# First batch reordered, Wk's first two chunks on ScalarE's queue, first wk_hi on VectorE

**Profile.** How to read it: one execution, slowest core, us unless ns; L and a number is a source line. 1 busy time by engine, 2 the same in 40 slices (tenths; PEclk the granted TensorE clock), 3 DMA queues, 4 the chain that set the end, 5 groups by cost and what they waited for, 6 DMA issues and landing times.

```text
span 1750.4 us, 28953 instructions
## 1 busy us (share of the span) xinstructions
PE 1743.9 (100%) x8932; PEld 1494.3 (85%) x8932; DVE 1386.9 (79%) x2737; ACT 798.1 (46%) x1408; POOL 1177.4 (67%) x1205
## 2 busy tenths in 40 slices
PE   9999999999999999999999999999999999999999
PEld 7788888888888888888888888888888888888888
DVE  7787887878877788878788778788787887887855
ACT  5544544444444445444444444444444544444432
POOL 4867667666776677666667766776666667667764
PEclk9999999999999999999999999999999999999999
DMA  7355545555455555455554555554555545555532
GB/s 248 65 129 121 108 111 123 125 137 97 106 125 123 129 121 99 117 124 123 133 104 104 126 124 130 114 104 118 124 123 130 110 101 125 124 133 103 109 78 73
DMA packets 843491, 206.55 MB, mean 118 GB/s; under 512 B 790863, under 2 KB 791119, under 8 KB 843365
## 3 DMA queue, kind: packets, MB, share of 16 engines
q1 hardware_dynamic: 777892, 196.80, 48.1%
q10 hardware_dynamic: 65472, 8.13, 2.8%
HBM read 73.75 MB, written 33.55 MB: 61 GB/s over the span
## 4 chain that ended last, share of the span: by engine, by line
PE 95%; DVE 1%; POOL 1%; DMA 1%; issue 1%; SPq 0%; ACT 0%; ACTq 0%; DVEq 0%; POOLq 0%
PE bank_gv L1187 13%; PE bank_gv L1188 13%; PE bank_gv L1189 13%; PE bank_af L1187 7%; PE bank_af L1188 7%; PE bank_af L1189 7%; PE bank_s L1188 6%; PE bank_s L1189 6%; PE bank_s L1187 6%; PE bank_s L1207 6%; PE bank_s L1206 6%; PE bank_s L1204 6%; DMA rows_blocks<-in_wkT 1%; POOL wf_lo L723 0%; POOL rows_blocks L741 0%
## 5 line engine op out<-in xcount | busy, mean ns | idle before, releaser
L664 POOL TENSOR_TENSOR xnT_lo<-xnT_lo,xnT_hi 128x512 fp32r<-128x512 f32 x124 | 155.9, 1289 | 156.9 <-DVE gT_lo L811 156.9
L467 ACT ACTIVATE row<-x_sb,offset,rstd 128x512 f32<-128x512 f32 x128 | 104.2, 814 | 302.8 <-POOL offset L685 302.8
L864 DVE TENSOR_TENSOR x_sb<-bank_s,x_sb 128x512 f32<-128x512 f32 x217 | 146.9, 688 | 96.2 <-PE bank_s L1207 94.8
L1187 PE MATMUL bank_gv<-wv_hi,ctx_hi 128*128 128x512 f32 x512 | 199.6, 390 | 0.7 <-issue 0.7
L1187 PE MATMUL bank_af<-v_hi,gT_hi 128*128 128x512 f32 x512 | 199.8, 390 | 0.4 <-DVE v_lo L811 0.4
L1187 PE MATMUL bank_gv<-xnT_hi,m_hi 128*128 128x512 f32 x512 | 199.8, 390 | 0.2 <-DVE gT_lo L1012 0.2
L1188 PE MATMUL bank_af<-v_lo,gT_hi 128*128 128x512 f32 x512 | 199.6, 390 | 0.0
L1187 PE MATMUL bank_s<-ctx_hi,gT_hi 128*128 128x512 f32 x512 | 199.3, 389 | 0.0
L1188 PE MATMUL bank_gv<-xnT_lo,m_hi 128*128 128x512 f32 x512 | 199.2, 389 | 0.0
L1189 PE MATMUL bank_gv<-wv_hi,ctx_lo 128*128 128x512 f32 x512 | 199.2, 389 | 0.0
L1189 PE MATMUL bank_af<-v_hi,gT_lo 128*128 128x512 f32 x512 | 199.2, 389 | 0.0
(11 more groups left out here) (176 smaller groups left out, 4692.7 us busy)
## 6 DMA issues: line engine op xcount, KB each, us to landing
x_sb<-in_x SPq DMA_DIRECT2D x128, 256.0 KB, 3.3
ctx_raw<-in_ctxT SPq DMA_DIRECT2D x32, 1024.0 KB, 5.6
out<-x_sb SPq DMA_DIRECT2D x127, 256.0 KB, 2.3
xnT_lo<-xn_blocks SPq DMA_DIRECT2D x496, 64.0 KB, 2.1
x1T_lo<-rows_blocks SPq DMA_DIRECT2D x496, 64.0 KB, 2.1
gT_lo<-rows_blocks SPq DMA_DIRECT2D x372, 64.0 KB, 2.1
gT_lo<-rows_blocks ACTq DMA_DIRECT2D x124, 64.0 KB, 2.2
x_sb<-in_wq SPq DMA_DIRECT2D x4, 256.0 KB, 4.6
```

Source lines behind the costliest of these rows:

```text
L467: act.activation(row[:, j % 2, :], x_sb[:, slot, j, :], ACT.Identity, bias=offset1[:, j:j + 1], scale=rstd1[:, j:j + 1]).then_inc(xn1_set, 1)
L664: pool.tensor_tensor(xnT_lo[:, c, :], full(xnT_lo[:, c, :]), full(xnT_hi[:, c, :]), ALU.subtract).then_inc(xnT_lo_set, 1)
L864: dve.tensor_tensor(y, halves(bank_), y, ALU.add).then_inc(f_taken, 1)
L1187: pe.matmul(bank_[:, :], l_hi, r_hi, start=(c == 0), stop=False)
```

**Timings so far.**

| | us |
|---|---|
| median of 3 runs | 1752.53 (1751.33 to 1752.82) |
| the profiled execution's own time | 1752.44 |
| its span in the trace | 1750.4 |
| TensorE (PE) busy | 1743.9 (100% of the span) |
| PEld, DVE, ACT, POOL busy | 1494.3, 1386.9, 798.1, 1177.4 |

**Computes.**

```python
def _xattn(query, key, value, Wq, bq, Wk, bk, Wv, bv):     # query = layernorm(x), key = value = ctx
    q = einsum('bnd,ed->bne', query, Wq) + bq
    k = einsum('bnd,ed->bne', key, Wk) + bk
    v = einsum('bnd,ed->bne', value, Wv) + bv
    attn = softmax(einsum('bqd,bkd->bqk', q, k), axis=-1)
    return einsum('bqk,bkd->bqd', attn, v)

def _ffn(h, W, b, lora_down, lora_up, down_aux, up_aux):   # h = layernorm(x)
    delta_w = up_aux @ (lora_up @ (lora_down @ down_aux))
    return einsum('bsi,oi->bso', h, W) + b + einsum('bsi,oi->bso', h, delta_w)

x = x + _xattn(layernorm(x), ctx, ctx, Wq, bq, Wk, bk, Wv, bv)   # x, ctx: 32 x 512 x 512, float32
x = x + _ffn(layernorm(x), W, b, lora_down, lora_up, down_aux, up_aux)
```

**Modification.** One warming product less. Wq and Wk get semaphores of their own. SyncE's order of loads is now wq0, wq1, x0, x1, wq2, wk2, x2, x3, bk, wq3, wk3; wk0 and wk1 are issued by ScalarE. The hi part of wk0 is made by DVE. In the first batch the stats of x, the hi and lo parts of M and of xn, the stats of the next x, `maximum(1)`, `probabilities(1)`, two lo parts of p, the last dot of the next x, and GpSimd's `add_bv`, lo parts of the weight sums and rstd of x1 change their places in the order of their engines. The last two transposes of x on TensorE follow the last step of M, the first two its third.

```diff
@@ -12,7 +12,7 @@
 P = 128
 Q = 32
 EPS = 1e-5
-WARMING_PRODUCTS = 9
+WARMING_PRODUCTS = 8
 
 
 def xattn_ffn_kernel(nc, x, ctxT, wq, wk, wkT, wvT, wT, bq, bk_column, bk, bv, b_ffn,
@@ -171,7 +171,8 @@
         bank_t_in, bank_t_out, bank_bk = bank_s[2], bank_s[1], bank_s[3]
 
 
-        wqk_in = [sem(f"wqk_in{c}") for c in range(NT)]
+        wq_in = [sem(f"wq_in{c}") for c in range(NT)]
+        wk_in = [sem(f"wk_in{c}") for c in range(NT)]
         wv_in = sem("wv_in")
         zeros_set = sem("zeros_set")
         warmed = sem("warmed")
@@ -185,6 +186,7 @@
         ones_set = sem("ones_set")
         u_summed = sem("u_summed")
         first_xn_set = [sem("first_xn_set0"), sem("first_xn_set2")]
+        first_wk_hi_set = sem("first_wk_hi_set")
         wqk_hi_set = sem("wqk_hi_set")
         wqk_lo_set = [sem(f"wqk_lo_set{e}") for e in range(NT)]
         m_done = sem("m_done")
@@ -319,9 +321,11 @@
             def load_x(b, slot, j):
                 sp.dma_start(x_sb[:, slot, j, :], x[b, tile(j), :]).then_inc(x_in[j], DMA)
 
-            def load_wqk(c):
-                sp.dma_start(wq_raw[:, c, :], wq[tile(c), :]).then_inc(wqk_in[c], DMA)
-                sp.dma_start(wk_raw[:, c, :], wk[tile(c), :]).then_inc(wqk_in[c], DMA)
+            def load_wq(c):
+                sp.dma_start(wq_raw[:, c, :], wq[tile(c), :]).then_inc(wq_in[c], DMA)
+
+            def load_wk(c):
+                sp.dma_start(wk_raw[:, c, :], wk[tile(c), :]).then_inc(wk_in[c], DMA)
 
             def load_ctx(b):
                 sp.dma_start(ctx_raw[:, :, :], ctxT[b].rearrange("(c p) s -> p c s", p=P)
@@ -333,13 +337,18 @@
                         to, blocks_ = block_move(blocks, whole, a, d)
                         sp.dma_start(to, blocks_).then_inc(landed, DMA)
 
-            load_wqk(0)
-            load_wqk(1)
-            for j in range(NT):
-                load_x(0, 0, j)
-            load_wqk(2)
+
+            load_wq(0)
+            load_wq(1)
+            load_x(0, 0, 0)
+            load_x(0, 0, 1)
+            load_wq(2)
+            load_wk(2)
+            load_x(0, 0, 2)
+            load_x(0, 0, 3)
             sp.dma_start(bk_col[:, :], bk_column).then_inc(bk_col_in, DMA)
-            load_wqk(3)
+            load_wq(3)
+            load_wk(3)
             sp.dma_start(ld3T_sb, lora_down3T).then_inc(lora_in, DMA)
             sp.dma_start(lu3_sb, lora_up3).then_inc(lora_in, DMA)
             sp.dma_start(down_sb, down_aux).then_inc(lora_in, DMA)
@@ -417,10 +426,15 @@
                 act.activation(row[:, 2 + j % 2, :], x_sb[:, slot, j, :], ACT.Identity, bias=offset[:, j:j + 1],
                                scale=rstd[:, j:j + 1]).then_inc(xn_set, 1)
 
+            for c in range(2):
+                act.dma_start(wk_raw[:, c, :], wk[tile(c), :]).then_inc(wk_in[c], DMA)
             for e in range(NT):
-                act.wait_ge(wqk_in[e], 2 * DMA)
+                act.wait_ge(wq_in[e], DMA)
                 act.activation(wq_hi[:, e, :], wq_raw[:, e, :], ACT.Identity).then_inc(wqk_hi_set, 1)
-                act.activation(wk_hi[:, e, :], wk_raw[:, e, :], ACT.Identity).then_inc(wqk_hi_set, 1)
+
+                if e > 0:
+                    act.wait_ge(wk_in[e], DMA)
+                    act.activation(wk_hi[:, e, :], wk_raw[:, e, :], ACT.Identity).then_inc(wqk_hi_set, 1)
 
             act.wait_ge(offset_set, 1)
             for j in range(2):
@@ -437,12 +451,12 @@
                 act.activation(xnT_hi[:, :, tile(j)], spread(bank_xnT[j]), ACT.Identity).then_inc(xnT_hi_set, 1)
 
             hi_of_m(0)
+            hi_of_m(1)
             first_hi_of_xn(0)
-            hi_of_m(1)
             first_hi_of_xn(1)
+            hi_of_m(2)
             first_hi_of_xn(2)
             first_hi_of_xn(3)
-            hi_of_m(2)
             hi_of_m(3)
             act.wait_ge(t_done, 1)
             act.activation(t_in, bank_t_in[0:STACK, :], ACT.Identity).then_inc(t_hi_set, 1)
@@ -540,15 +554,19 @@
                     hi_of_v(0)
                     probabilities(0)
                 if not last:
-                    for j in range(NT):
-                        norm_of_x(b + 1, next_slot, j)
+                    norm_of_x(b + 1, next_slot, 0)
+                    norm_of_x(b + 1, next_slot, 1)
+                    if first:
+                        probabilities(1)
+                    norm_of_x(b + 1, next_slot, 2)
+                    norm_of_x(b + 1, next_slot, 3)
                 if not first:
                     hi_of_v(0)
                     probabilities(0)
                 if not first:
                     hi_of_quarter(A11)
                     hi_of_quarter(A12)
-                probabilities(1)
+                    probabilities(1)
                 if not first:
                     hi_of_quarter(A22)
                 else:
@@ -716,12 +734,12 @@
                     pool.tensor_tensor(wf_lo[:, w, :, :], w_quarter(wfT_raw, rows, columns), full(wf_hi[:, w, :, :]),
                                        ALU.subtract).then_inc(wf_lo_set, 1)
 
-            def los_of_wf_sums():
+            def lo_of_wf_sum(n):
                 pool.wait_ge(wt_sum, 4)
-                for n, w in enumerate((T1, T2, T3, T4)):
-                    pool.wait_ge(wt_hi_set, n + 1)
-                    pool.tensor_tensor(wf_lo[:, w, :, :], wt_raw(n), full(wf_hi[:, w, :, :]), ALU.subtract
-                                       ).then_inc(wt_lo_set, 1)
+                pool.wait_ge(wt_hi_set, n + 1)
+                w = (T1, T2, T3, T4)[n]
+                pool.tensor_tensor(wf_lo[:, w, :, :], wt_raw(n), full(wf_hi[:, w, :, :]), ALU.subtract
+                                   ).then_inc(wt_lo_set, 1)
 
             def w12_of_sums():
                 pool.tensor_tensor(w12_raw, full(wf_lo[:, T1, :, :]), full(wf_hi[:, T1, :, :]), ALU.add
@@ -758,18 +776,18 @@
                     sums_of_wf()
                     los_of_wf()
                     pool.wait_ge(bias_in, 2 * DMA)
-                    add_bv(b, slot, 0)
-                    add_bv(b, slot, 1)
-                    los_of_wf_sums()
-                    add_bv(b, slot, 2)
-                    add_bv(b, slot, 3)
+                    for j in range(NT):
+                        add_bv(b, slot, j)
+                    for n in range(3):
+                        lo_of_wf_sum(n)
                     lo_of_xn(b + 1, 0)
+                    rstd_of_x1(b, 0)
+                    lo_of_wf_sum(3)
+                    rstd_of_x1(b, 1)
                     lo_of_xn(b + 1, 1)
-                    rstd_of_x1(b, 0)
                     lo_of_xn(b + 1, 2)
-                    rstd_of_x1(b, 1)
+                    rstd_of_x1(b, 2)
                     lo_of_xn(b + 1, 3)
-                    rstd_of_x1(b, 2)
                     q_dot_bk_of(b + 1, next_slot)
                     rstd_of_x1(b, 3)
                 else:
@@ -869,14 +887,20 @@
                 dve.tensor_tensor(x_sb[:, slot, j, :], bank_af[j % 2][:, :], x_sb[:, slot, j, :], ALU.add
                                   ).then_inc(y_set, 1)
 
+            dve.wait_ge(wk_in[0], DMA)
+            dve.tensor_copy(wk_hi[:, 0, :], wk_raw[:, 0, :]).then_inc(first_wk_hi_set, 1)
             for e in range(NT):
-                dve.wait_ge(wqk_hi_set, 2 * e + 1)
+                dve.wait_ge(wqk_hi_set, max(2 * e, 1))
                 lo_of(wq_lo[:, e, :], wq_raw[:, e, :], wq_hi[:, e, :], wqk_lo_set[e])
-                dve.wait_ge(wqk_hi_set, 2 * e + 2)
+                if e == 0:
+                    dve.wait_ge(first_wk_hi_set, 1)
+                else:
+                    dve.wait_ge(wqk_hi_set, 2 * e + 1)
                 lo_of(wk_lo[:, e, :], wk_raw[:, e, :], wk_hi[:, e, :], wqk_lo_set[e])
-                if e == 1:
-                    for j in range(NT):
-                        stats_of_x(0, 0, j)
+                if 1 <= e < 3:
+                    stats_of_x(0, 0, 2 * e - 2)
+                    stats_of_x(0, 0, 2 * e - 1)
+                if e == 2:
                     means_of_x(0)
 
             def sum_of_u(e):
@@ -906,12 +930,12 @@
                 lo_of(xnT_lo[:, :, tile(j)], spread(bank_xnT[j]), xnT_hi[:, :, tile(j)], xnT_lo_set)
 
             lo_of_m(0)
+            lo_of_m(1)
             first_lo_of_xn(0)
-            lo_of_m(1)
             first_lo_of_xn(1)
+            lo_of_m(2)
             first_lo_of_xn(2)
             first_lo_of_xn(3)
-            lo_of_m(2)
             lo_of_m(3)
             sum_of_u(1)
             for half in first_xn_set:
@@ -967,6 +991,12 @@
                 dve.wait_ge(pT_hi_set, j + 1)
                 lo_of(pT_lo[:, :, tile(j)], spread(bank_s[j]), pT_hi[:, :, tile(j)], pT_lo_set)
 
+            def first_dot(of, j):
+
+                if of == 1 and j == 0:
+                    dve.wait_ge(xn_turned, count(0, NT - 1))
+                dot_of_x(of, of, j, row[:, 2 + j % 2, :])
+
             def second_part(b, slot, first=False, last=False):
 
```

(34 more changed lines are left out.)

**Estimate beforehand.** It took TensorE's way to the second batch's fourth g product at 80.3 us as the bound. Gains of 0.75, perhaps 0.2 more, 0.8 and 0.5 made about 2.1 us: 1752.5 - 2.1 = 1750.4 us, range 1749.2 to 1751.8.

**After the run.** The edit hardly moved the run time (-0.17%).

With the change the kernel takes 1749.11 us (median of 15 runs, 1748.63 to 1749.89), beside 1752.25 us for the kernel before on the same chip (15 runs, 1751.33 to 1752.91): ratio 0.9983, 95% interval 0.9977 to 0.9990, so 3.1 us faster. The profiled execution took 1749.4 us, its span is 1747.5 us (1750.4 before).

The account below looks back on a forecast made before the run.

Parts of the forecast that it names:

- What bounds the kernel: TensorE waits for nothing behind 80.3 us, the second batch's fourth g product; only reaching that point sooner can pay.
- Three gaps: TensorE's waits before 35.51, 50.55 and 62.78 us, given as 0.9, 0.8 and 0.5 us; forecast gains 0.75, 0.8 and 0.5.
- three of the four bn_stats: Before 35.51 us lo_of_g(2) queues behind four bn_stats; v(0)'s last three products end near 37.6 instead of 38.35, 0.75 us gained.
- `maximum(1)` and `probabilities(1)` moved forward: Before 50.55 us TensorE lacks 0.8 us, as maximum(1) follows the turns of x; 0.8 us gained.
- the last lo part of v moved ahead of a dot product: Before 62.78 us TensorE lacks 0.5 us, the last v_lo standing behind a dot of 1.65 us; 0.5 us gained.
- the last xnT_lo just in time: GpSimd's last xnT_lo ends at 71.7 us instead of 72.8, when the last chunk of batch 1's first g product is due.
- a gap of 0.35 us: TensorE's gap before 80.30 us, where rstd, norm and turn of x1 come late; 0.2 us of it stays.
- TensorE's own earlier start: About 0.5 us sooner through Wk on ScalarE's queue, more at chunks 2 and 3; absorbed, as v(0) also needs wv_lo.
- comes with the same bytes ahead of it: wkT's transfer, ahead of wv_lo's four pieces ending at 36.85 us, has unchanged bytes ahead of it; no gain in the sum.
- perhaps 0.2 more if the transfers start denser: Possible extra gain of 0.2 us at v(0), beside the 0.75 us there.

**Why the prediction was right in direction and 1 us short.**

The forecast was 2.1 us faster, the result is 3.1 us. wkT is the transpose of Wk, which GpSimd multiplies with bq; "the landing of wkT" is the start of those products, which wait for that load. g, v and p are the steps of a batch, g(2) and v_lo(3) their chunks and lo parts, xnT_lo the lo part of the transposed next x, and wv_lo that of Wv.

**What bounds the kernel: right.** The forecast said that TensorE waits for nothing behind about 80 us, so that only the way there counts. The two traces stand 3.0 us apart at 80 us and 2.9 at the end of the span (1750.4 and 1747.5).

**The main cause of the measured 3.1 us is the new order of the first batch, 2.1 us; the second is an earlier landing of wkT.** The reordering alone, with the loads as before, made the kernel 2.2 us faster (1749.81 beside 1751.99 us, 95% interval of the ratio 0.9978 to 0.9996). In the traces it is worth 2.07 us: 0.63 us between the landing of wkT and the first scores, 1.44 us from there to the second batch's fourth g product, from which TensorE waits for nothing. The six other traces show the same two distances within 0.1 us, each by its order, but for the second of them with GpSimd's old order.

**Three gaps closed about as sized.** The forecast gave 0.75 us for three of the four bn_stats (the statistics of the next x) moved behind the lo part of g(2), limited by GpSimd's wv_lo; it was 0.63, and TensorE does wait for wv_lo, ahead of the last chunk of v(0). It gave 0.8 us for `maximum(1)` and `probabilities(1)` moved forward; the second transpose of p went from 1.57 to 2.37 us ahead of before, 0.80. It gave 0.5 us for the last lo part of v moved ahead of a dot product, and the product that needs it gained 0.53. The products right behind these two gaps gained a little more, so that the two brought 0.87 and 0.67 us. With the 0.10 us lost in the next step that makes the 1.44. The forecast's sum, 2.1 us, agrees with the 2.07 measured from the landing on, in part by luck: its terms were 0.12 too high, 0.07 and 0.17 too low, and it left out that loss.

**GpSimd's end of the first batch: the two places swapped.** The forecast had the last xnT_lo just in time, and of a gap of 0.35 us ahead of the second batch's g(3) it had 0.2 us left. TensorE in fact lost 0.48 us at xnT_lo (the product at 71.17 us stands 2.63 us ahead of before, its predecessors 3.11), since it arrived sooner than reckoned, and the gap at g(3) closed altogether. Together the two cost 0.1 us (3.11 ahead of them, 3.01 behind), where the forecast's two figures made a gain of 0.15 that its sum left out. With GpSimd's old order put back alone, the xnT_lo wait went, two waits for a lo part of g came, and the way from the scores was 0.50 us longer: the new order was worth having.

**TensorE's own earlier start is absorbed: right; its source: wrong.** Whether M, the product of Wq and Wk that TensorE forms first, began at 4.7 or at 5.3 us, the scores began 18.62 to 18.68 us behind the landing of wkT in all five kernels with the new order. The 1.0 us that TensorE was ahead at the first g came to nothing by itself. But the forecast put about 0.5 us of this start down to Wk on ScalarE's queue. With the queue alone changed M began at 5.28 us (5.32 before), and with all of Wk on SyncE's queue and the rest of the change in place at 4.72. So it comes from the rest of the first stage: one warming product less, the first hi part of Wk on VectorE, the separate semaphores. Which of them was not tried.

**The step that failed: wkT "comes with the same bytes ahead of it", so "perhaps 0.2 more if the transfers start denser", and nothing in the sum.** In the two traces GpSimd's products on wkT began at 19.07 and 18.13 us, 0.94 sooner, and as everything up to steady state hangs on that landing, it was passed on whole: with only the part of the change ahead of g, wkT came 1.44 us sooner and the second batch's g(3) 1.40. Bytes ahead in the queue were the wrong measure, as the DMAs' rate is not constant. With one queue its lowest half-microsecond slice between 3.5 and 5 us was 176 to 221 GB/s; with Wk's first two chunks on ScalarE's queue the three slices held 307 to 406. A shallower dip follows there at 5.5 us (217 to 316 GB/s), but the lead stays: by 6 us 1.14 to 1.18 MB had moved with one queue and 1.31 to 1.42 MB with two. The mean lead of 0.21 MB is worth 0.5 us at the later 390 GB/s (an estimate). Over all traces the landing was at 18.72 us on average with one queue (19.07, 18.39, 18.70) and at 17.95 with two (18.13, 17.63, 17.60, 17.69, 18.71), 0.77 us apart with a scatter of 0.7 to 1.1 us inside each group. The 18.71 is of an execution 1.2 us slower than its kernel's median; the typical landings, estimated from the medians, are 18.3 to 18.9 us with one queue and 17.5 to 17.8 with two.

The times say about the same: with all of Wk back on SyncE's queue the whole change brought 2.3 us and not 3.1; the queue alone brought 0.4 us, the queue on top of the reordering 2.6. That the queue is the cause of the landing's share is well supported, not settled: each of these steps is smaller than the interval of its ratio (1.6 us to either side). Why one queue leaves the dip was not tried. With two engines issuing, six loads had been started by 2.2 us, with one four, and nothing here tells this apart from an effect of the queue itself.

The Trainium skill, "DMA: Bandwidth & Descriptors", section "Issuing engines are not separate DMA queues", holds that transfers issued by several engines run on the same 16 DMA engines and that this only saves the issuing sequencer's time. The traces agree in that the rate under way is the same, 414 GB/s at its highest with one queue and 418 with two; what the second queue changed was the start, where SyncE also reached wkT's issue at 9.06 us instead of 9.64.

The Trainium skill's "SBUF — State Buffer", section "SBUF: two separate sides", says that a DVE instruction with two SBUF inputs and a GpSimd one that reads SBUF exclude each other for a whole instruction. The dots, which have two such inputs, fit that: 0.69 us while GpSimd was idle (37.45 us in the trace before), 1.65 us beside its chain (58.43 us). In the trace before this dot stood ahead of the last lo part of v; in the trace after it stands behind it, the lo part waits only for ScalarE's hi part, and the gap is gone. The move was not tried apart from the rest of the reordering.

**What to carry to other kernels.**

Find the one arrival on which the first steady stretch hangs and measure every start as a distance from it; here one distance fell from 19.3 to 18.65 us by order alone and was blind to everything TensorE did sooner. When an engine with a fixed order makes pieces for TensorE and other work, put the piece in front and the statistics and dots behind it. A load's landing isn't given by its place in the queue: read the rate slice by slice, and where it dips while only one engine issues, try letting an idle one issue some of the first loads.

**What the runs showed of the hardware that was not expected.**

The landing of a transfer scattered by 0.7 to 1.1 us between traces at nearly the same issue times: with the loads of before, the products on wkT began at 19.07 and 18.39 us (both issued at 9.64 us), and with ScalarE issuing two chunks at 17.60 to 18.71 (issued at 8.91 to 9.07). The scatter goes with a second dip of the DMAs' rate: between 12 and 14 us the DMAs moved 0.49 MB in the two traces with the latest landings of the two groups, and 0.56 to 0.62 MB in the other six; what causes it stays open. Since everything behind it hangs on that landing, this moves the whole kernel; for a difference of 1 us, one trace on either side is not enough.

The DMAs' rate in the first microseconds depends on who issues: 287, 229 and 193 GB/s in the slices from 3.5 to 5 us with SyncE alone, 406, 389 and 340 where nothing but the issue of two of the 256 KB loads was moved to ScalarE.
